# Start and end of a pair-attention kernel: warm-up transposes, first steps one at a time, a deeper ring of products, and a tail on 64 partitions

**Profiler page.** How to read it: one execution, slowest core, us unless ns; L and a number is a source line. 1 busy time by engine, 2 the same in 40 slices (tenths; PEclk the granted TensorE clock), 3 DMA queues, 4 the chain that set the end, 5 groups by cost and what they waited for, 6 DMA issues and landing times.

```text
span 1140.8 us, 63299 instructions
## 1 busy us (share of the span) xinstructions
PE 1117.5 (98%) x29001; PEld 550.5 (48%) x29001; DVE 1053.8 (92%) x1691; ACT 981.2 (86%) x1219; POOL 0.7 (0%) x6
## 2 busy tenths in 40 slices
PE   6999999999999999999999999999999999999995
PEld 3445444444444444454544544554444444544442
DVE  7999999998999989999899998999999899998983
ACT  5888888888988888888888888888889888898884
POOL 0000000000000000000000000000000000000000
PEclk9999999999999999999999999999999999999998
DMA  2231211312212221122212113122131221222110
GB/s 58 39 70 26 67 30 35 67 29 63 41 29 63 41 56 35 29 65 39 58 35 68 29 34 70 28 64 41 25 67 36 58 39 29 63 41 57 23 25 23
DMA packets 220376, 51.31 MB, mean 45 GB/s; under 512 B 216016, under 2 KB 216016, under 8 KB 220112
## 3 DMA queue, kind: packets, MB, share of 16 engines
q1 hardware_dynamic: 220112, 47.27, 20.2%
HBM read 34.11 MB, written 13.12 MB: 41 GB/s over the span
## 4 chain that ended last, share of the span: by engine, by line
PE 98%; DVE 1%; SPq 1%; DMA 0%; ACT 0%; issue 0%; ACTq 0%
PE slot L296 60%; PE logit_bank L316 30%; PE slot L277 4%; PE slot L264 4%; DMA x_rows<-in_r_x 0%; PE slot L342 0%; SPq L193 0%; ACT hidden L369 0%; DVE weighted L468 0%; SPq L223 0%; SPq L227 0%; SPq L225 0%; SPq L230 0%; DVE logits L448 0%; DVE row_max L452 0%
## 5 line engine op out<-in xcount | busy, mean ns | idle before, releaser
L369 ACT ACTIVATE hidden<-slot,b_col 128x780 f32<-128x780 f32 x1024 | 874.7, 909 | 118.5 <-PE slot L296 118.5
L431 DVE TENSOR_TENSOR inner<-xt 128x760 f32<-128x760 f32 x1024 | 907.8, 943 | 51.3 <-PE slot L296 50.8
L296 PE MATMUL slot<-inner,w_block 64*32 64x390 f32 x16384 | 781.4, 489 | 0.0
L296 PEld LDWEIGHTS slot<-inner,w_block 64*32 64x32 f32 x16384 | 314.1, 107 | 331.0 <-issue 271.3
L316 PE MATMUL logit_bank<-hidden,w_window 64*32 64x390 f32 x8192 | 442.9, 487 | 0.6 <-ACT hidden L369 0.6
L316 PEld LDWEIGHTS logit_bank<-hidden,w_window 64*32 64x32 f32 x8192 | 155.3, 105 | 183.5 <-ACT hidden L369 85.6
L353 ACT COPY xt<-slot 128x640 f32<-128x640 f32 x64 | 44.3, 692 | 20.4 <-PE slot L264 20.4
L264 PE MATMUL slot<-ident,x_rows 128*128 128x128 f32 x320 | 50.1, 288 | 9.7 <-DMA x_rows<-in_r_x 9.7
L438 DVE TENSOR_TENSOR inner<-xt 128x80 f32<-128x80 f32 x256 | 59.4, 232 | 0.0
L264 PEld LDWEIGHTS slot<-ident,x_rows 128*128 128x128 f32 x320 | 34.6, 143 | 49.5 <-issue 44.1
L277 PE MATMUL slot<-xt,x_scaled 64*40 64x40 f32 x4096 | 52.9, 205 | 0.0
(11 more groups left out here) (28 smaller groups left out, 27.0 us busy)
## 6 DMA issues: line engine op xcount, KB each, us to landing
x_rows<-in_r_x SPq DMA_DIRECT2D x128, 160.0 KB, 3.1
gram<-gram_dram SPq DMA_DIRECT2D x32, 400.0 KB, 3.8
gram_dram<-gram_rows SPq DMA_DIRECT2D x512, 12.5 KB
gram_dram<-gram_rows SPq DMA_DIRECT2D x256, 25.0 KB
w_rows<-in_L_rec_W SPq DMA_DIRECT2D x2, 16.0 KB, 2.3
wl_col<-in_L_rec_Wl SPq DMA_DIRECT2D x2, 0.2 KB, 2.3
b_col<-in_L_rec_b SPq DMA_DIRECT2D x2, 0.2 KB, 2.3
w_window<-in_L_rec_W SPq DMA_DIRECT2D x2, 0.2 KB, 2.3
```

The costliest lines, as they stand in the source:

```text
L296: last = nc.tensor.matmul(banks[to:to + QUAD, ab * BANK:ab * BANK + HALF], w1_block[rows, of:of + QUAD], inner[rows, at:at + HALF], start= ...
L369: nc.scalar.activation(hidden[s % RING][:, half * PAIRS:(half + 1) * PAIRS].rearrange("p (a n) -> p a n", a=2), banks_of("layer", s, half) ...
L431: nc.vector.tensor_tensor(window_view(inner, to + half * HALF, [[PAIRS, STEP_DUOS], [SPAN, SHIFTS], [1, SPAN]]), window_view(fields, at + ...
```

**Starting point.**

| | before |
|---|---|
| median of 3 runs | 1143.27 us (1142.77 to 1143.77) |
| the profiled execution | 1142.66 us |
| its span | 1140.8 us |
| PE busy | 1117.5 us, 98% of the span |
| DVE busy | 1053.8 us, 92% |
| ACT busy | 981.2 us, 86% |
| mean granted PE clock | 0.995 |

**Reference program.**

```python
p, q = x[:, ROW, :], x[:, COL, :]          # the 780 pairs of 40 fields
inner = p * q
h = relu(einsum('bpe,he->bph', inner, W1) + b1)
logits = einsum('bph,oh->bpo', h, W2) + b2
attn = softmax(logits, axis=1)
y = sum(inner * attn, axis=1) @ Wl.T + bl
```

**Patch.**

- PE makes 12 transposes of ident before the first chunk's turn and 12 more after that of the weights; chunk 1 is turned after step 1 and no longer before step 0.
- The second half of the first chunk of x is loaded by a DMA that ACT issues; the first stays on SP.
- The first chunk's copy out of PSUM and its extension are done in two parts: the first 4 duos (two steps), then the other 12.
- `first_layer` waits for the products of each half by itself, with a count of its own for each step; the 80-element products of two steps are made between the halves of the first of them.
- INNER_RING goes from 8 to 16 steps.
- Sums of a round go straight into their column of stats; round_stats and its copy are gone.
- The last round's maximum, bias and exponentials are done bank by bank from PSUM, without the copy to logits.
- The end: one matmul with a 64x64 piece of ident moves partitions 64 to 127 of stats to partitions 0 to 63; the arithmetic is done there on 64 partitions with 32 elements to each statistic, and the resulting ratio is turned by two transposes to 16 partitions.

```diff
-    INNER_RING = 8
+    INNER_RING = 16
...
+    FIRST_DUOS = 4
+    WARM_UP = [12, 12]
...
-        def inner_to(s):
-            return 5 * (s // 2 + 1)
+        def inner_to(s, half):
+            return 5 * (s // 2) + 2 * (s % 2) + 2 + half
...
-        turn_after = {n * CHUNK_STEPS + TURN_AT: n for n in range(2, CHUNKS)}
+        turn_after = {max(n * CHUNK_STEPS + TURN_AT, 1): n for n in range(1, CHUNKS)}
...
-        place = {("turn", 0): 0, ("weights", 0): 1, ("turn", 1): 2}
+        place = {("turn", 0): 0, ("weights", 0): 1}
...
-                    sp.wait_ge(stats_kept, r)
+                    sp.wait_ge(sums_done, SUMS * r)
...
-            load_chunk(0)
+            sp.dma_start(x_rows[0][:, :, 0, :], x_chunks[0, 0]).then_inc(x_loaded[0], 16)
...
-                if half == 0:
-                    pe.wait_ge(inner_ready, inner_to(s))
+                pe.wait_ge(inner_ready, inner_to(s, half))
...
+            def warm_up(count):
+                for _ in range(count):
+                    nc.tensor.transpose(logit_bank[:, 0:P], ident[:, :], ident[:, :])
             pe.wait_ge(ident_ready, 2)
+            warm_up(WARM_UP[0])
             turn_chunk(0)
             pe.wait_ge(w1_loaded, 2 * 16)
             nc.tensor.transpose(banks_of("weights", 0)[:, 0:P], w1_rows[:, :], ident[:, :]).then_inc(slots_filled, 1)
-            turn_chunk(1)
+            warm_up(WARM_UP[1])
...
-            pe.wait_ge(stats_kept, ROUNDS)
+            pe.wait_ge(sums_done, SUMS * ROUNDS)
             pe.wait_ge(slots_emptied, len(place))
-            for n in range(4 * STEP_DUOS):
-                last = nc.tensor.transpose(slot[0][0:ROUNDS, n * P:(n + 1) * P], stats[:, n, :], ident[:, :])
-            last.then_inc(stats_turned, 1)
+            upper = slice(TILE, P)
+            nc.tensor.matmul(slot[0][0:TILE, 0:4 * STEP_DUOS * ROUNDS], ident[upper, upper],
+                             stats[upper, :, :].rearrange("p n r -> p (n r)"), start=True, stop=True,
+                             tile_position=(TILE, 0)).then_inc(stats_turned, 1)
+            pe.wait_ge(ratio_ready, 1)
+            for j in range(STEP_DUOS):
+                last = nc.tensor.transpose(slot[1][0:ROUNDS, j * TILE:(j + 1) * TILE],
+                                           ratio[:, j * ROUNDS:(j + 1) * ROUNDS], ident[0:TILE, 0:TILE])
+            last.then_inc(ratio_turned, 1)
...
+                for first, last in (((0, FIRST_DUOS), (FIRST_DUOS, CHUNK_DUOS)) if n == 0 else ((0, CHUNK_DUOS),)):
+                    copied = nc.scalar.copy(
+                        window_view(xt[n % XT_RING], first * EXT, [[EXT, last - first], [TT, U], [1, TT]]),
+                        window_view(banks_of("turn", n), first * U, [[U, last - first], [1, U], [P, TT]]))
+                    copied.then_inc(slots_emptied if last == CHUNK_DUOS else first_turned, 1)
...
+                if r == ROUNDS - 1:
+                    act.wait_ge(bias_ready, r + 1 + j)
+                    source = logit_bank[:, j * BANK:j * BANK + HALF]
...
+            act.dma_start(x_rows[0][:, :, 1, :], x_chunks[1, 0]).then_inc(x_loaded[0], 16)
...
-            copy_turned(1)
...
+            act.wait_ge(down_ready, 2)
...
+            def extend_first():
+                dve.wait_ge(first_turned, 1)
+                whole = xt[0][:, :].rearrange("p (d f) -> p d f", f=EXT)
+                nc.vector.tensor_copy(whole[:, 0:FIRST_DUOS, FIELDS:EXT], whole[:, 0:FIRST_DUOS, 0:SPAN]).then_inc(
+                    xt_ready, 1)
...
                 dve.wait_ge(slots_emptied, count_to("turn", n))
                 whole = xt[n % XT_RING][:, :].rearrange("p (d f) -> p d f", f=EXT)
-                nc.vector.tensor_copy(whole[:, :, FIELDS:EXT], whole[:, :, 0:SPAN]).then_inc(xt_ready, 1)
+                duos = slice(FIRST_DUOS, CHUNK_DUOS) if n == 0 else slice(0, CHUNK_DUOS)
+                nc.vector.tensor_copy(whole[:, duos, FIELDS:EXT], whole[:, duos, 0:SPAN]).then_inc(xt_ready, 1)
...
-                if in_chunk == 0:
-                    dve.wait_ge(xt_ready, n + 1)
+                if s == 0:
+                    dve.wait_ge(xt_ready, 1)
+                elif in_chunk == 0 or s == FIRST_DUOS // STEP_DUOS:
+                    dve.wait_ge(xt_ready, n + 2)
                 if s >= INNER_RING:
-                    dve.wait_ge(slots_filled, count_to("layer", s - INNER_RING, 1))
+                    dve.wait_ge(slots_filled, count_to("layer", s - INNER_RING + (s + 1) % 2, 1))
...
+                    if s % 2 == 0 and half == 0:
+                        duos = 2 * STEP_DUOS
+                        nc.vector.tensor_tensor(
+                            window_view(inner, to + SHIFTS * SPAN, [[PAIRS, duos], [HALF, 2], [1, LAST]]),
+                            window_view(fields, at, [[EXT, duos], [SPAN + LAST, 2], [1, LAST]]),
+                            window_view(fields, at + SPAN, [[EXT, duos], [SPAN + LAST, 2], [1, LAST]]),
+                            ALU.mult).then_inc(inner_ready, 1)
...
+            def softmax_of_last_round(r):
+                dve.wait_ge(steps_scored, STEPS)
+                dve.wait_ge(exp_done, 2 * r)
+                for j in range(STEP_DUOS):
+                    nc.vector.reduce_max(row_max[:, j:j + 1], logit_bank[:, j * BANK:j * BANK + HALF], AX_X).then_inc(
+                        max_ready, 1)
+                    dve.wait_ge(max_ready, r + 1 + j)
+                    nc.vector.tensor_scalar(stats[:, j, r:r + 1], row_max[:, j:j + 1], b2_col[:, 0:1], None,
+                                            ALU.add).then_inc(dve_chain, 1)
+                    dve.wait_ge(dve_chain, r + 1 + j)
+                    nc.vector.tensor_scalar(exp_bias[:, j:j + 1], stats[:, j, r:r + 1], -1.0, b2_col[:, 0:1],
+                                            ALU.mult, ALU.add).then_inc(bias_ready, 1)
...
+                        accum_out=stats[rows, 6 + j, r:r + 1]).then_inc(sums_done, 1)
+                dve.wait_ge(sums_done, SUMS * r + 3 * (j + 1))
...
-            extend(0)
+            extend_first()
             for s in range(STEPS):
                 products(s)
+                if s == 0:
+                    extend(0)
...
-            softmax_of_round(ROUNDS - 1)
+            softmax_of_last_round(ROUNDS - 1)
...
+            lower = slice(0, TILE)
+            pairs = STEP_DUOS * ROUNDS
+            moved = slot[0][lower, 0:4 * pairs]
+            maximum = [stats[lower, 0:STEP_DUOS, :], moved[:, 0:pairs].rearrange("p (j r) -> p j r", j=STEP_DUOS)]
+            sums = [stats[lower, STEP_DUOS:4 * STEP_DUOS, :].rearrange("p (n j) r -> p n (j r)", n=3),
+                    moved[:, pairs:4 * pairs].rearrange("p (n q) -> p n q", n=3)]
+            chained = [ROUNDS - 1 + STEP_DUOS]
...
-            chain(nc.vector.tensor_copy(maxima[:, :, :, :], maximum))
...
+            chain(nc.vector.tensor_tensor(top[:, :, :], maximum[0], maximum[1], ALU.max))
+            for half in range(2):
+                nc.vector.tensor_tensor(down[:, half, :, :], maximum[half], top[:, :, :], ALU.subtract).then_inc(
+                    down_ready, 1)
...
+            for half in range(2):
+                last = nc.vector.tensor_tensor(part[:, half, :, :], sums[half],
+                                               window_view(scale, half * pairs, [[0, 3], [1, pairs]], lower), ALU.mult)
+                if half == 0:
+                    last.then_inc(dve_chain, 1)
+                    chained[0] += 1
+            chain(last)
+            chain(nc.vector.tensor_tensor(total[:, :, :], part[:, 0, :, :], part[:, 1, :, :], ALU.add))
             chain(nc.vector.tensor_tensor(weighted_sum[:, :], total[:, 1, :], total[:, 2, :], ALU.add))
             chain(nc.vector.reciprocal(inverse[:, :], total[:, 0, :]))
-            chain(nc.vector.tensor_tensor(ratio[:, :], weighted_sum[:, :], inverse[:, :], ALU.mult))
-            nc.vector.tensor_scalar(y_out[:, :].rearrange("r (a k j) -> r j a k", a=2, j=STEP_DUOS),
-                                    ratio[:, :].rearrange("r (j a k) -> r j a k", j=STEP_DUOS, a=2),
+            nc.vector.tensor_tensor(ratio[:, :], weighted_sum[:, :], inverse[:, :], ALU.mult).then_inc(ratio_ready, 1)
+            dve.wait_ge(ratio_turned, 1)
+            rounds = slice(0, ROUNDS)
+            nc.vector.tensor_scalar(y_out[:, :].rearrange("r (q j) -> r j q", j=STEP_DUOS),
+                                    slot[1][rounds, 0:P].rearrange("r (j q) -> r j q", j=STEP_DUOS),
                                     bl_col[rounds, 0:1], None, ALU.add).then_inc(y_ready, 1)
```

More of the change, by code:

```diff
@@ L93, in pair_attention_kernel @@
         exp_bias = sb("exp_bias", [P, STEP_DUOS])
-        round_stats = sb("round_stats", [P, 4 * STEP_DUOS])
         stats = sb("stats", [P, 4 * STEP_DUOS, ROUNDS])
[L99 to L107, removed]
+        top = sb("top", [TILE, STEP_DUOS, ROUNDS])
+        down = sb("down", [TILE, 2, STEP_DUOS, ROUNDS])
+        scale = sb("scale", [TILE, 2, STEP_DUOS, ROUNDS])
```

(35 more changed lines are left out.)

34 lines of the change are left out of this document (9 added, 25 removed).

**Predicted.** PE, with 98% of the chain, was taken as the bound, so only start and end could give: 3.0 + 4.3 = 7.3 us, meaning 1135.4 from the profiled time or 1136.0 from the median, taken as 1135.7; range 1133.8 to 1138.8.

**After the run.** New time over old: 0.9929, so faster.

The changed kernel takes 1135.51 us (median of six, 1135.19 to 1135.86) against 1143.52 for the kernel before (six runs beside them, 1142.77 to 1144.78): ratio 0.9929 [0.9919, 0.994]. The profiled executions took 1135.53 (span 1133.7) and 1142.66 (span 1140.8), so the traces have 7.1 to explain and the medians 8.0: the traced execution of the kernel before is quicker than each of its other runs (1142.77 to 1145.14). The prediction said 1135.7.

A forecast was written before the change was run, and what follows sets the result against it.

The forecast's parts named there:

- x and the first product: At the start: x's transposes begin at 4.14, VectorE's extension at 5.81, first product at 6.03 instead of 7.18, 1.15 earlier.
- the rival of a late second half: At the start: ACT's table load stays ahead of its DMA, x comes late, 1.2 us lost, 1136.9; chance 0.2.
- VectorE to its copy: First round: VectorE gains 0.95 + 2.07 = 3.02, so its copy of logits starts at 82.33 instead of 85.35.
- the step: First round: a ring of 16 removes VectorE's waits on PE, its 2.07 us of idle time before the copy of logits.
- The stop before the score: Before round 1's first score: PE waits for the copy of logits, standing about 0.9 us longer than before.
- the start's gain: Up to round 1's first score: VectorE decides, and the start gives 3.0 us.
- The clock: PE's start: whether transposes raise the clock can't be told; x's five are priced slow, about 0.5 less if it rises.
- Extra waits: First layer, each half: 512 more waits on PE; a second wait already met shows no time, so nothing.
- the slower rival: Half 1 of every step: extra waits cost PE 0.03 each, 15.4 us in all, giving 1151; slower in 0.06.
- The end: After the last score: the end gives 4.3 us, between 3.2 and 4.85.
- the 1.1 for PE in the 4.3: One piece of the end's forecast gain: 1.1 us less, with bounds of 0.6 and 1.3.
- the three pieces: Work after the last score: up to PE 1.24 us less, then 1.1 less, then arithmetic 1.98 less.

**Why the prediction held.**

- **x and the first product**: 4.13 for the transposes (4.14 foretold), 5.81 and 6.05 for extension and product (5.81, 6.03). The table load stayed behind the DMA, so the rival of a late second half fell. How much of it is ACT's DMA varies, as the kernel with both halves on SP shows; the copy in two parts and the later turn of chunk 1 were not run alone.
- **VectorE to its copy**: 82.08 (82.33 foretold), no idle time. The 2.07 went, but not as the step has it, "INNER_RING 16 removes its waits on PE": the ring's part is 0.48, and PE's earlier first layer did the rest, which the prediction doesn't name. That the size came out is luck. The step also gave the ring too little: rings of 8 under the new order cost 1.3 in every round, so the ring is a condition of the single steps and not a gain of 2.07 beside them.
- **PE**: first layer 7.29 (7.2), gram matrix 1 at 18.33 (18.4). The number was right for another reason: it waits 0.56 for the scaled rows, which end at 18.28 (18.27 foretold as the floor); PE itself would have been there at 17.8. The stop before the score was 0.68 (0.9), the start's gain 3.28 (3.0). That VectorE sets it is shown by the kernel without warm-up and by the copy after step 6.
- **The clock**: the second twelve transposes took 1.80 where the first took 2.82, with transposes alone before them, and the first 32 matmuls 1.66. The prediction priced the matmuls with the slow stretch of before; they were quick, and PE was ready at 17.8 and not at 18.4. The five transposes of x were slow (1.32, where those of chunk 1 at 11.46 took 0.77), as priced. The moment of the change moves: in the other executions with this start the five took 0.91 to 1.33 and the second twelve 1.47 to 2.46. The granted clock of these stretches reads 1.00 at either pace, so durations have to tell: here the pace rose behind transposes alone, and without the warm-up the first 64 matmuls took 4.64 instead of 3.58. What sets the pace, no view shows. The quicker pace changed little (without the warm-up the first score of round 1 came 0.11 later), since VectorE sets the start's end.
- **Extra waits**: nothing foretold, 0.3 ns each measured; the slower rival fell.
- **The end**: 4.61 (4.3 foretold). PE starts at +4.33 instead of +4.63: the second bank's maximum (1124.63) runs without waiting for the end of the first bank's bias, so a bank takes 0.98 and not 1.10. No run shows what the 1.1 for PE in the 4.3 rests on; in its place the traces show PE's part as a whole, 1.91 before (1131.97 to 1133.88) and 0.79 after (1127.98 to 1128.77), so 1.12 less, at granted clock 0.50 in both (and the same in a window from 1127.95 to 1128.80). The rest 3.18 (3.15), each instruction within 0.03 but for the turn of y (0.42, 0.56 foretold) and y_out (0.37, 0.31 foretold), which offset each other in part. The bounds of the three pieces add up to 3.1 and 4.7 and not to 3.2 and 4.85, which moves the low end of the range by 0.1.
- **The middle** was not in the sum: it lost 0.83 in the profiled execution. This, with 0.28 and 0.31 too little at both ends, is how 7.3 came out at 7.1 by the traces. By medians the gain is 8.0, near the 7.89 of the two ends, and 7.3 is 0.7 short; that 1135.7 lies within 0.2 of 1135.51 is partly luck, since the kernel before came out at 1143.52 and the forecast started from 1142.66 and 1143.27.

**What to carry to other kernels.**

When a start gets shorter, follow both engines to the next point at which they meet: PE gained 4.05 and kept 3.28, because a copy placed by hand after step 7 came last, and moving that one number gave 0.76 more by the traces, about 1.0 by medians (1134.55). When an instruction for two steps is moved to the first of them, its ring loses a place; count it before the ring is sized. Of two pieces of work on PE that stand next to each other, ask what their being neighbours saves (0.16 in a chunk here) before putting something between.

**What was not expected of the hardware.**

- PE's stops of 0.1 to 1.4 with no releaser lie partly in other chunks from one execution to the next, and partly come back in the same ones (34, 39, 52). In the changed kernel's first profile two are over 0.2 (0.36 and 0.24); with gram matrices ahead of scores they came in 5 of 15 places and in eleven chunks of 63.
- A gram matrix's first weight load waits 0.64 behind a score and 0.17 behind a turn, whose own wait is 0.64 in either order (39.4 over 62 turns in the changed kernel, 38.8 over 61 with the turn between).
- On VectorE, at the end of the changed kernel, 32 elements on 64 partitions took 0.18 (1128.77), 96 took 0.25 (1130.05), and a reciprocal of 32 took 0.34 (1130.55).
